# Routing inside the attention loop, expert outputs kept per slot, and one product with Wo for each token

## The edit

- The stage of its own for routing is gone. The routing of four tiles of 128 tokens (a pair of batches) is done in small steps between the steps of the attention loop, which has one more iteration: twelve vector steps in one iteration, the rest in the next, with 8 small products for the ranks.
- Each expert has a region of 4096 places in a list in DRAM. GpSimd writes the token numbers of each pair of batches into it by eight indirect transfers of 128 single words. At the end one indirect gather reads the parts of the lists that hold the 71 tiles, and one transpose and one copy make the gather index of them.
- W1 is loaded and split in the last iterations of the attention loop: the high part on ScalarE, the low part on VectorE, in place, in halves of an expert.
- The expert stage ends at the gate. Each tile's 128 x 512 hidden rows are stored to DRAM in the order of the slots. Its loop is unrolled, and its gathers run up to four tiles ahead.
- A new last stage goes over the 32 tiles of 128 tokens: two indirect gathers bring the two hidden rows of each token, which are weighted and added, transposed, multiplied with Wo, and added to the residual and to bo times the sum of the weights. The result is stored by a plain transfer.

```diff
@@ -154,6 +188,15 @@
     BANKS = ({"attnT": -2, "k": LEAD, "v": LEAD, "oT1": -1},
              {"proj": -2, "xT": LEAD, "q": LEAD, "oT0": -1},
              {"m3": -1, "m0": 0, "m1": 0, "xn2T": -2, "m2": 0, "gate": -2})
+    RANK_BANK = 2
+    ROUTE_STEPS = 22
+    def pair_begun(i):
+        return (i - 4) // 2 if i % 2 == 0 and active(i - 4) else None
+    def pair_ended(i):
+        return (i - 5) // 2 if i % 2 == 1 and active(i - 5) else None
     ROW_OF = {name: lag for fills in BANKS for name, lag in fills.items()}
     BANK = {name: n for n, fills in enumerate(BANKS) for name in fills}
...
@@ -233,10 +284,20 @@
             if active(i - 2):
                 at_least(sp, s["xn2_done"], i - 2, 1, 1)
                 sp.dma_start(xn2_dram[i - 2], xn2[:]).then_inc(s["xn2_stored"], 16)
+            if i == BATCH - 1:
+                for done, count in ((s["xn_done"], BATCH), (s["xT_filled"], BATCH), (s["ctxT_lo_done"], BATCH),
+                                    (s["v_saved"], BATCH), (s["q_filled"], BATCH),
+                                    (s["k_stacked"], STACK_DMAS * BATCH), (s["q_stacked"], STACK_DMAS * BATCH),
+                                    (s["scoresT_filled"], HEADS * (BATCH - 2))):
+                    sp.wait_ge(done, count)
+                load_w1(0, 1, 2, 3, 4)
             if i == BATCH:
-                sp.wait_ge(s["scoresT_filled"], BATCH * HEADS)
-                for e in range(EXPERTS // 2):
-                    sp.dma_start(keep["w1_raw"][:, :, e, :], expert_w1(io, e)).then_inc(keep["w1_in"][e], 16)
+                sp.wait_ge(s["scoresT_filled"], HEADS * BATCH)
+                load_w1(5, 6, 7)
+                sp.wait_ge(s["pv_filled"], NQ * BATCH)
...
+            pe.wait_ge(s["picks_ready"], p + 1)
+            out = misc[:, RANK_BANK, :]
+            flat = picks[:].rearrange("p t e -> p (t e)")
+            width = PAIR_TILES * E
+            nc.tensor.matmul(out[:, 0:width], later[:], flat, start=True, stop=False)
+            for back in range(1, PAIR_TILES):
+                nc.tensor.matmul(out[:, back * E:width], ones_bf[:], flat[:, 0:width - back * E],
+                                 start=False, stop=(back == PAIR_TILES - 1))
+            for t in range(PAIR_TILES):
+                last = nc.tensor.matmul(out[:, width:width + E], ones_bf[:], picks[:, t, :],
+                                        start=(t == 0), stop=(t == PAIR_TILES - 1))
+            last.then_inc(s["ranked"], 1)
...
+        def w1_high(e, c):
+            if e >= 4 and c == 0:
+                if e in (5, 6):
+                    act.wait_ge(s["proj_filled"], BATCH)
+                if e == 7:
+                    act.wait_ge(s["x2_stored"], 16 * BATCH)
+                    act.wait_ge(s["xn2_done"], BATCH)
...
+                    nc.scalar.activation(expl[:], lowered[:], ACT.Exp).then_inc(s["route_exp"], 1)
+                if i == BATCH and step < 10:
+                    w1_high(step // 2, step % 2)
+                if i == BATCH + 1 and 5 <= step < 9:
+                    w1_high((step + 5) // 2, (step + 5) % 2)
+                if i == BATCH + 2 and step in (4, 5):
+                    w1_high(7, step - 4)
...
+        def route_begin(p, step):
+            tiles = slice(PAIR_TILES * p, PAIR_TILES * (p + 1))
+            def after(n):
+                dve.wait_ge(s["route_step"], p * ROUTE_STEPS + n)
+            if step == 0:
+                at_least(dve, s["gate_saved"], 2 * p + 1, 1, 1)
+                red(r_max[:], logits[:, tiles, :], AX.X, ALU.max).then_inc(s["route_step"], 1)
+            if step == 1:
+                after(1)
+                tt(lowered[:], logits[:, tiles, :], by_token(r_max[:]), ALU.subtract).then_inc(s["route_step"], 1)
+            if step == 5:
+                dve.wait_ge(s["route_exp"], p + 1)
+                red(r_sum[:], expl[:], AX.X, ALU.add).then_inc(s["route_step"], 1)
+            if step == 6:
+                after(3)
+                nc.vector.reciprocal(r_inv[:], r_sum[:]).then_inc(s["route_step"], 1)
+            if step == 7:
+                after(4)
...
+        def route_end(p, step):
+            tiles = slice(PAIR_TILES * p, PAIR_TILES * (p + 1))
...
+                after(17)
+                nc.vector.tensor_copy(picks[:], tmp[:]).then_inc(s["picks_ready"], 1)
+            if step == 8:
+                dve.wait_ge(s["ranked"], p + 1)
+                dve.wait_ge(s["regions_set"], 1)
+                if p > 0:
+                    dve.wait_ge(s["rank_saved"], p)
+                width = PAIR_TILES * E
+                counts = misc[:, RANK_BANK, :]
+                tt(rank[:], counts[:, 0:width].rearrange("p (t e) -> p t e", e=E),
+                   taken[:].unsqueeze(1).to_broadcast([P, PAIR_TILES, E]), ALU.add).then_inc(s["route_step"], 1)
+                after(18)
+                tt(taken[:], counts[:, width:width + E], taken[:], ALU.add).then_inc(s["rank_saved"], 1)
+            if step == 9:
+                after(18)
+                for k in range(2):
+                    tt(row_of[:, k], top[:, k, tiles, :], rank[:], ALU.mult).then_inc(s["route_step"], 1)
+            if step == 10:
+                after(20)
+                for k in range(2):
+                    red(dest[:, k, tiles], row_of[:, k], AX.X, ALU.add).then_inc(s["route_step"], 1)
+            if step == 11:
+                after(22)
+                nc.vector.tensor_copy(dest_idx[:, :, tiles], dest[:, :, tiles]).then_inc(s["dest_ready"], 1)
+        def w1_low(e, c):
+            dve.wait_ge(w1_hi_done, 2 * e + c + 1)
+            tt(w1_raw[:, e, c, :].bitcast(F32R), w1_raw[:, e, c, :], w1_hi[:, e, c, :].bitcast(F32),
+               ALU.subtract).then_inc(w1_lo_done, 1)
...
+                if pair_begun(i) is not None:
+                    route_begin(pair_begun(i), step)
+                if pair_ended(i) is not None:
+                    route_end(pair_ended(i), step)
+                if i == BATCH and step < 10:
+                    w1_low(step // 2, step % 2)
+                if i == BATCH + 1 and 6 <= step < 10:
+                    w1_low((step + 4) // 2, (step + 4) % 2)
...
+        dve.wait_ge(s["rank_saved"], BATCH // 2)
+        then(tt(count[:], taken[:], put["region"], ALU.subtract))
+        then(tt(passed[:], count[:].unsqueeze(2).to_broadcast([P, E, NT]),
+                put["tile_starts"].unsqueeze(1).to_broadcast([P, E, NT]), ALU.is_gt))
+        then(red(tiles[:], passed[:], AX.X, ALU.add))
...
+        nc.vector.tensor_copy(tile_row[:], row[:]).then_inc(s["tile_rows_set"], 1)
...
+        nc.vector.tensor_copy(keep["tile_expert"][:], tile_of[:]).then_inc(s["tile_expert_set"], 1)
+        for c in range(KC):
+            w1_low(7, c)
+        dve.wait_ge(s["lists_turned"], 1)
+        then(nc.vector.tensor_copy(keep["gather_idx"][:], misc[:, RANK_BANK, 0:SLOT_TILES]))
+        dve.wait_ge(w1_lo_done, KC * E)
+        dve.wait_ge(s["tile_expert_set"], 1)
...
@@ -655,223 +929,29 @@
                                         ALU.add).then_inc(s["x_res_done"], 1)
             if active(i + LEAD + 1):
                 first_norm(i + LEAD + 1)
...
-def routing_program(nc, io, keep, ctx):
...
+            if pair_ended(i) is not None:
+                p = pair_ended(i)
+                if p == 0:
+                    pool.wait_ge(s["route_in"], 32)
+                    pool.wait_ge(s["lists_blank"], 16)
+                pool.wait_ge(s["dest_ready"], p + 1)
+                for t in range(PAIR_TILES * p, PAIR_TILES * (p + 1)):
+                    for k in range(2):
+                        nc.gpsimd.indirect_dma_start(
+                            out=places, in_=put["token"][:, t:t + 1], in_offset=None,
+                            out_offset=bass.IndirectOffsetOnAxis(ap=dest_idx[:, k, t:t + 1], axis=0)
+                        ).then_inc(s["listed"], 16)
+        pool.wait_ge(s["tile_rows_set"], 1)
+        pool.wait_ge(s["listed"], 16 * 2 * NT)
+        nc.gpsimd.indirect_dma_start(
+            out=tile_lists[:], out_offset=None, in_=lists_by_tile,
+            in_offset=bass.IndirectOffsetOnAxis(ap=tile_row[:], axis=0)).then_inc(s["lists_in"], 16)
...
+    @block.sync
+    def _(sp):
+        sp.dma_start(wo_raw[:], io["WoT"].rearrange("(c p) n -> p c n", p=P)).then_inc(s["wo_in"], 16)
+        sp.dma_start(keep["bo2"][:], io["bo2"].partition_broadcast(P)).then_inc(s["bo_in"], 16)
+        for t in TILES:
+            past(sp, s["g_done"], t)
+            sp.dma_start(hidden_dram[t], g[t % HIDDEN_RING][:]).then_inc(stored[t % HIDDEN_RING], 16)
...
     @block.gpsimd
     def _(pool):
...
+        for t in TILES:
+            past(pool, s["xT_filled"], t - RING)
             nc.gpsimd.indirect_dma_start(
-                out=rows[par][:], out_offset=None, in_=io["rows"],
-                in_offset=bass.IndirectOffsetOnAxis(ap=from_rows[par][:], axis=0)
-            ).then_inc(gathered[par], 16)
...
```

(194 more changed lines are left out.)

669 lines of the change are left out of this document (268 added, 401 removed).

## The computation

```python
x = x + xattn(layernorm(x), ctx, ctx)      # softmax(q k^T / 4) v, then @ Wo + bo

def ffn(x, Wg, W1, b1, Wo, bo):            # called with layernorm(x)
    gate_scores = softmax(x @ Wg.T)                    # 8 experts
    topk_val, topk_idx = top_k(gate_scores, 2)
    topk_val = topk_val / (topk_val.sum(-1) + 1e-9)
    comb = (one_hot(topk_idx, 8) * topk_val[..., None]).sum(-2)
    for e in range(8):
        a, b = split(x @ W1[e].T + b1[e], 2)
        g = a * sigmoid(b)
        out = out + (g @ Wo.T + bo) * comb[..., e:e+1]
    return out
x = x + ffn(layernorm(x), Wg, W1, b1, Wo, bo)
```

## The kernel as it stood

| what | us |
|---|---|
| median of 3 runs | 920.07 (911.92 to 925.08) |
| the profiled execution, its own time | 926.99 |
| its span | 924.9 |
| TensorE busy | 775.5 (84%) |
| VectorE busy | 607.4 (66%) |
| ScalarE busy | 406.0 (44%) |
| GpSimd busy | 404.0 (44%) |
| TensorE busy from 30 to 430 | 359.9 of 400 |
| TensorE busy from 480 to 540 | 7.9 of 60 |
| TensorE busy from 560 to 900 | 337.1 of 340 |

### One profiled run, no edit

How to read it: one execution, slowest core, us unless ns; L and a number is a source line. 1 busy time by engine, 2 the same in 40 slices (tenths; PEclk the granted TensorE clock), 3 DMA queues, 4 the chain that set the end, 5 groups by cost and what they waited for, 6 DMA issues and landing times. The chain is left out here.

```text
span 924.9 us, 20461 instructions
## 1 busy us (share of the span) xinstructions
PE 775.5 (84%) x5619; PEld 611.2 (66%) x5620; DVE 607.4 (66%) x1208; ACT 406.0 (44%) x844; POOL 404.0 (44%) x858
## 2 busy tenths in 40 slices
PE   3597999888989998999840166999999999999993
PEld 2465666556666666666530165888888888888882
DVE  4355666776766666656518994777777777777772
ACT  2145555555555555545616062433343334433341
POOL 2312323333443332322237703666666666666663
PEclk9659889999898998887955557999999999999997
DMA  4964557777655666661158101333333333333332
GB/s 126 134 99 87 94 102 124 127 128 113 89 104 107 114 110 127 103 92 35 50 216 340 62 4 31 57 58 52 55 55 58 53 52 57 58 52 52 56 54 24
DMA packets 73439, 81.12 MB, mean 88 GB/s; under 512 B 12176, under 2 KB 68928, under 8 KB 73248
## 3 DMA queue, kind: packets, MB, share of 16 engines
q1 hardware_dynamic: 59744, 61.43, 33.7%
q0 software_dynamic: 13632, 18.91, 12.9%
HBM read 37.01 MB, written 17.83 MB: 59 GB/s over the span
## 5 line engine op out<-in xcount | busy, mean ns | idle before, releaser
L525 DVE TENSOR_REDUCE neg_max<-scores 128x2 f32<-128x512 f32 x256 | 170.7, 685 | 123.6 <-PE scores L366 123.1
L433 ACT ACTIVATE probs<-scoresT 128x512 f32<-128x512 f32 x256 | 146.5, 594 | 149.3 <-PE scoresT L361 148.2
L981 POOL DMA_INDIRECT out_rows<-y,to_rows x71 | 115.6, 1628 | 78.6 <-DMA out_rows<-y,to_rows 28.7
L361 PE MATMUL scoresT<-q_stack,k_stack 49*128 49x256 f32 x512 | 122.7, 338 | 32.0 <-DMA q_stack<-m_row 23.2
L361 PEld LDWEIGHTS scoresT<-q_stack,k_stack 49*128 49x128 f32 x512 | 79.5, 201 | 77.6 <-DMA q_stack<-m_row 30.8
L366 PE MATMUL scores<-k_stack,q_stack 48*128 48x256 f32 x512 | 125.6, 344 | 2.5 <-DVE neg_max L525 2.3
L620 POOL TENSOR_TENSOR norm<-mv,eps 128x2 f32<-128x2 f32 x32 | 6.2, 195 | 247.4 <-DVE mv L497 237.8
L1048 ACT ACTIVATE y<-y_biased,weight 128x256 f32<-128x256 f32 x71 | 36.1, 509 | 163.8 <-DVE y_biased L1074 121.5
L1083 DVE TENSOR_TENSOR gate_in<-hb_ps,b_all 128x512 f32<-128x512 f32 x71 | 49.1, 692 | 85.4 <-PE hb_ps L999 84.6
L964 POOL DMA_INDIRECT rows<-token_rows,from_rows x71 | 73.8, 1039 | 56.6 <-POOL from_rows L960 56.6
L366 PEld LDWEIGHTS scores<-k_stack,q_stack 48*128 48x128 f32 x512 | 80.3, 203 | 4.8 <-DVE neg_max L525 3.8
(11 more groups left out here) (173 smaller groups left out, 1969.1 us busy)
## 6 DMA issues: line engine op xcount, KB each, us to landing
k_stack<-k_hi SPq DMA_DIRECT2D x64, 128.0 KB, 4.0
q_stack<-q_hi SPq DMA_DIRECT2D x64, 128.0 KB, 4.7
w_raw<-in_W1T SPq DMA_DIRECT2D x8, 1024.0 KB, 8.6
x_rows<-in_x SPq DMA_DIRECT2D x16, 256.0 KB, 4.2
ctxT<-in_ctxT SPq DMA_DIRECT2D x16, 256.0 KB, 4.5
k_stack<-k_lo SPq DMA_DIRECT2D x32, 128.0 KB, 4.4
q_stack<-q_lo SPq DMA_DIRECT2D x32, 128.0 KB, 5.5
x_again<-in_x SPq DMA_DIRECT2D x16, 256.0 KB, 4.2
```

What stands on the lines that cost most here:

```text
L361: return nc.tensor.matmul(st[:, h % 2, t * TOK:(t + 1) * TOK], stacked(ks, b, h, M_ROW + 1)[:, t * P:(t + 1) * P], stacked(qs, b, h, M_ROW ...
L433: nc.scalar.activation(probs[:, h % 8, :], st[:, h % 2, :], ACT.Exp).then_inc(s["exp_done"], 1)
L525: nc.vector.tensor_reduce(neg_max[:, :, h:h + 1], mx[:, h % 2, :].rearrange("p (t k) -> p t k", t=QT), AX.X, ALU.max, negate=True).then_in ...
L981: nc.gpsimd.indirect_dma_start(out=io["out"], in_=y[par][:], in_offset=None, compute_op=ALU.add, out_offset=bass.IndirectOffsetOnAxis(ap=t ...
```

## Timing with the edit

Run time went up by 6.9%.

The changed kernel takes 982.95 us (median of 4 runs, 977.2 to 986.92), the kernel before 922.58 in the runs beside it (911.92 to 931.65): the ratio is 1.069 (95% interval 1.057 to 1.081). It is slower by about 60 us where it was forecast to be faster by 52.

A forecast was written before the change was run, and what follows sets the result against it. TensorE was taken to bound the experts, which begin at about 535 us and end near 757; the last stage adds 99 and its start and end 12: 757 + 99 + 12 = 868 us, range 846 to 897.

The forecast's parts named there:

- The step that failed: Routing left after the last pair of batches: eight indirect writes were put at over 1 us each.
- a part of 31 us: After the last pair: some 22 vector steps, eight writes, their landing, list gather and first rows, 31 us in place of 75.
- the 5 us for the loop: In the attention loop: the extra vector steps of routing were to add 5 us.
- the slower rival that was named: Expert tile bound by the VectorE and ScalarE chain at 4.0 us: +64, giving 932 us; slower in all had chance 0.03.
- The expert tile without Wo: Expert stage: a tile falls from 4.83 to 3.1 us, so 71 tiles cost 220 us, 123 less.
- the four transposes that go: Expert tile: four of six transposes leave with Wo, saving about 0.35 us a tile.
- the end of the tiles at 757: Expert stage: the tiles were to begin at about 535 us and end near 757.
- The removal of the routing stage: Between attention and experts: about 31 us in place of 75, 44 less, against +12 and +5 in the loop.
- forecast 17: Attention loop: W1 loads and splits in its last iterations (+12 us) and extra vector steps (+5).
- a forecast of 535: Start of the experts: about 535 us, against about 562 before the change.
- The last stage: New stage of 32 token tiles: 3.1 us each, estimated between 2.0 and 3.9; 99 us, plus 12 for start and end.

## Looking back

### Why the prediction was wrong

The prediction was 868 us, in a range from 846 to 897, with 0.92 for faster; the time is 983. Its parts, taken in order:

- **The main cause of the slower time is the 64 indirect writes of token numbers, single words of 4 bytes close together in DRAM.** Without them the same kernel takes 871.5 us, 111 less and faster than before by 5.6%. Added to the old kernel alone, 56 such writes cost 119 us. The last sixteen landed at a rate of one in 2.5 us, which makes 20 us for a burst of eight. While a burst lands, the small placements of the row maxima, without which the next scores can't begin, are late: waits of up to 12.7 us, 78 us in all against 23 before and 29 without the writes. In the iteration of the sixth burst the load of W1 is late too, and TensorE waits 15.3 us behind it. The bursts lengthen six iterations of the attention loop by 83 us together, and some 22 us of what the loop loses are the same products at a lower mean clock (0.81 against 0.89), and the last two bursts keep the list gather waiting for 19 us after the loop.
- **The step that failed** is the one that priced the eight indirect writes at "over 1 us each" and only after the last pair. That is the time GpSimd takes to issue one (0.96 us busy, 1.26 from one to the next), and it was taken from the row of the old row gather, which reads. The page before had one row of an indirect write, with rows of 1 KB in place of words, and it went unused (shown below); it says nothing of neighbouring words either. For the landing of the eight writes the prediction allowed a part of 31 us, from the last gate logits to the first expert product; that stretch is 46 us. The six bursts among the scores were given no term at all; the 5 us for the loop were for the vector steps. The range had no room for it, and the slower rival that was named, a chain that holds the expert tile at 4.0 us, was not what happened. The row of the page before:

```profile
L981 POOL DMA_INDIRECT out_rows<-y,to_rows x71 | 115.6, 1628 | 78.6 <-DMA out_rows<-y,to_rows 28.7
```

- **What makes the words dear is that they lie close together.** The same words 512 bytes apart give 888 us, rows of 512 bytes at the same places 881 (one run), pieces of 64 bytes 879, and 16 words in place of 128 to a write 886, all 7 to 16 us above the kernel with no writes. The Trainium skill, DMA: Bandwidth & Descriptors, Specifications, says that below 512 bytes a transfer becomes a read-modify-write. Shortness alone doesn't give this price, since single words far apart showed none; whether a read-modify-write takes place, no run shows. That several writes to one stretch of memory have to wait for one another would fit, but it is argued and not shown; what unit of memory they would share, and whether the spread over DRAM as a whole matters, was not tried.
- **The expert tile without Wo was right.** Forecast were 3.1 us a tile and 220 us for 71; it is 3.12 from one tile to the next and 224.5 us. A small term was misread: the four transposes that go take 0.44 us, not 0.35, by the starts in the kernel before (705.47, and 705.91 for the next ones), which would have given 2.98 us. And 535 + 220 is 755, so that the end of the tiles at 757 holds two more than its terms.
- **The removal of the routing stage was right once the writes are cheap.** Without the writes the last gate logits come at 500.9, 13 us later than before (forecast 17), and the first expert product follows 20 us after them. With the words 512 bytes apart, where the writes cost little more than their issue as the prediction assumed, the logits come at 507.9, the product follows 29 us after (forecast 31), and the experts start at 537, against a forecast of 535.
- **The last stage was 10 us short.** Forecast were 99 + 12 us, it took 121: some 106 for the tiles and 15 for its start and its end, of which 10 pass before the first transpose. A tile lasts 3.31 us, near the forecast 3.1, but this was partly luck: the price was put between 2 us and 3.9 us, the latter for the DMA engines at 197 GB/s, and they are not what ends the waits. From 900 to 950 they moved 237 GB/s at a share of 0.82, so the 0.77 MB of a tile would take some 2.7 us of full share (estimated), and from 870 to 970 VectorE waited only once for gathered rows, 1.5 us. One tile of the last stage in the trace after:

```profile
905.61 0.68 DVE L1291 TENSOR_TENSOR gT_lo<-gT_ps,gT_hi 128x512 fp32r<-128x512 f32 x1
...
905.75 0.65 PE L1231 MATMUL gT_ps<-ident,hidden 128*128 128x128 f32 x4 [1.23 <-DVE hidden L1273]
...
906.44 0.60 ACT L1264 ACTIVATE gT_hi<-gT_ps 128x512 fp32r<-128x512 f32 x1 [2.10 <-PE gT_ps L1231]
...
907.19 0.64 PE L1247 MATMUL y_ps<-wo_hi,gT_lo 128*128 128x256 f32 x4
...
907.92 0.43 DVE L1299 TENSOR_TENSOR y<-y_ps,x_biased 128x256 f32<-128x256 f32 x1 [1.24 <-issue]
908.26 0.74 DVE L1273 SCALAR_TENSOR_TENSOR hidden<-pair,pick_weight,first 128x512 f32<-128x512 f32 x1
...
909.06 0.66 PE L1231 MATMUL gT_ps<-ident,hidden 128*128 128x128 f32 x4 [1.23 <-DVE hidden L1273]
```

From transpose to transpose it is 3.31 us (905.75 to 909.06). TensorE transposes a tile (905.75) and then does the twelve products of the tile before it, which end at 907.83; VectorE adds their bias and residual (907.92), only then weighs and adds the hidden rows two tiles on (908.26), and the next transpose (909.06) waits for that. TensorE waits 48.9 us for these rows in all, 10.0 of them at the start of the stage. That this order of work sets the 3.31 us is read from the trace; no run changed it.

The parts add up: without writes 521 + 226 + 121 = 868, the span of that run. That this is the 868 of the forecast is a coincidence: it is the time of a kernel that issues no list writes, while the forecast had them in it, and it is reached with errors of -14 us (start of the experts, forecast 535), +4 (the tiles, 222) and +10 (the last stage, 111). The fair comparison is the kernel with the words 512 bytes apart, 888 us, inside the stated range of 846 to 897.

### What to carry to other kernels

An indirect write has two prices: the issue, about 1.26 us on GpSimd here, and the time until its words have landed, during which the small transfers that other engines wait for can be late. The second can be larger, and the busy time of the instruction does not show it. Before a scatter is put beside a latency-bound loop, measure the second one in that very form. Words of 4 bytes at neighbouring places cost 2.5 us per 128; laid 512 bytes apart they cost little more than their issue. So a list that is read back once may be better padded than compact; the reading of a padded list was not tried here.

### What the runs showed of the hardware that was not expected

- An indirect write of 128 neighbouring words needs 2.5 us to land (16 writes in 39.6 us), and with 64 of them TensorE waited 78.1 us for the placements. With 128 rows of 512 bytes to a write, 64 KB, these waits were 30.6 us in all, near the 28.7 without any write.
- A burst that has the DMA engines to itself leaves almost no mark on the page: a share of 0.02 from 592 to 604 us and of 0.00 from 604 to 623. Beside other transfers it shows as a high share at a low rate, 0.97 at 35 GB/s (207 to 212 us), since the others' packets take longer. In the changed kernel five slices of the attention loop that hold or follow a burst have a DMA digit of 7 to 9 (tenths of the DMA share) with 64 to 89 GB/s; before, no slice with such a digit was under 113, and without the writes none was under 109.
- The long stalls dropped the granted TensorE clock to 0.50 (207 to 212 us and 212 to 217 us), and the work right after ran at that level (217 to 222 us, TensorE busy for 5.00 of 5.00 us). Without the writes the mean clock from 30 to 430 was 0.91, with them 0.83.
